# Front attention block: exponentials in pairs of banks, scores over three banks, and small VectorE work moved

**Trace summary.** One profiled execution on the slowest core, in us unless ns is written; L12 is line 12 of the kernel. 1 busy time (PEld: TensorE's weight loads), 2 busy tenths in 40 slices (PEclk: granted clock), 3 DMA queues, 4 the chain that ended last, 5 costly groups with the idle time before them and its releaser, 6 DMA issues. The chain is left out here.

```text
span 874.3 us, 11382 instructions
## 1 busy us (share of the span) xinstructions
PE 803.7 (92%) x3830; PEld 538.3 (62%) x3830; DVE 592.6 (68%) x1049; ACT 347.9 (40%) x594; POOL 237.3 (27%) x301
## 2 busy tenths in 40 slices
PE   7779799999799999998999999998888999999987
PEld 6534444444488877886887446867654666565545
DVE  4775777776668888896556713776466766776563
ACT  2556577778342222223332334321333434334310
POOL 3355355550222222212120011114021322231221
PEclk9988999999999999999999999999999999999999
DMA  8775455512131222215220920003411101110000
GB/s 224 251 222 174 165 181 181 180 37 97 49 104 51 95 94 96 96 56 186 96 96 25 405 106 1 1 1 93 123 53 38 30 20 48 50 37 13 13 13 24
DMA packets 34165, 83.55 MB, mean 96 GB/s; under 512 B 7298, under 2 KB 13188, under 8 KB 31012
## 3 DMA queue, kind: packets, MB, share of 16 engines
q1 hardware_dynamic: 31216, 79.28, 27.5%
q10 hardware_dynamic: 2900, 3.66, 1.4%
HBM read 65.47 MB, written 2.10 MB: 77 GB/s over the span
## 5 line engine op out<-in xcount | busy, mean ns | idle before, releaser
L936 POOL TENSOR_TENSOR RW<-RW,RB 128x1024 f32<-128x1024 f32 (+1 forms) x28 | 54.2, 1939 | 179.4 <-DMA RB<-in_base 170.3
L515 DVE TENSOR_REDUCE mx<-ps 128x4 f32<-128x512 f32 x128 | 83.1, 686 | 26.8 <-PE ps L337 26.5
L454 ACT ACTIVATE PT<-ps 128x512 f32<-128x512 f32 x128 | 73.5, 598 | 44.3 <-PE ps L360 43.5
L990 ACT ACTIVATE WH<-RB 128x1024 fp32r<-128x1024 f32 (+1 forms) x28 | 23.7, 847 | 143.4 <-DVE RB L1004 110.2
L360 PE MATMUL ps<-Q,KB 128*128 128x512 f32 x128 | 70.4, 555 | 8.9 <-DVE rrep L534 7.8
L1035 PE MATMUL ps<-XH,WH 128*128 128x512 f32 x208 | 65.1, 394 | 0.6 <-DVE WLO L1010 0.4
L337 PE MATMUL ps<-KB,Q 96*128 96x512 f32 x128 | 53.5, 433 | 12.3 <-DVE mx L515 8.1
L1035 PE MATMUL ps<-XLO,WH 128*128 128x512 f32 x208 | 64.1, 389 | 0.0
L1035 PE MATMUL ps<-XH,WLO 128*128 128x512 f32 x208 | 64.1, 389 | 0.0
L2112 POOL TENSOR_TENSOR be_var<-be_mv,eps 128x1 f32<-128x1 f32 x40 | 7.8, 195 | 207.2 <-DVE be_mv L1997 207.1
L1010 DVE TENSOR_TENSOR WLO<-RB,WH 128x1024 fp32r<-128x1024 f32 (+1 forms) x28 | 32.2, 1149 | 41.4 <-ACT WH L990 41.4
(11 more groups left out here) (341 smaller groups left out, 1809.6 us busy)
## 6 DMA issues: line engine op xcount, KB each, us to landing
SW<-in_w SPq DMA_DIRECT2D x7, 1536.0 KB, 6.6
SB<-in_base SPq DMA_DIRECT2D x7, 1536.0 KB, 10.4
Q<-QH SPq DMA_DIRECT2D x120, 64.0 KB, 2.0
RW<-in_w SPq DMA_DIRECT2D x14, 512.0 KB, 3.7
RB<-in_base SPq DMA_DIRECT2D x14, 512.0 KB, 4.5
Q<-QL SPq DMA_DIRECT2D x60, 64.0 KB, 2.0
RW<-in_w SPq DMA_DIRECT2D x14, 256.0 KB, 2.9
RB<-in_base SPq DMA_DIRECT2D x14, 256.0 KB, 3.3
```

The lines of the kernel that those rows point to most:

```text
L454: nc.scalar.activation(s.PT[:, j % DEPTH, :], ps[:, 2 + j % 2, :], ACT.Exp, scale=SCALE).then_inc(exp_done, 1)
L515: nc.vector.tensor_reduce(s.mx[:, q, g, 0:HL], ps[:, j % 2, :].rearrange("p (h k) -> p h k", h=HL), AX.X, ALU.max).then_inc(s_taken, 1)
L936: self.nc.gpsimd.tensor_tensor(part(s.RW, first, p), part(s.RW, first, p), part(s.RB, first, p), ALU.subtract).then_inc(self.diff_done, 1)
```

**Timings so far.**

- time, median of 3: 874.43 us (873.42 to 876.59)
- profiled execution, its own time: 877.14 us
- span of the profile: 874.3 us
- PE busy: 803.7 us (92%)
- DVE busy: 592.6 us (68%)
- ACT busy: 347.9 us (40%)
- POOL busy: 237.3 us (27%)
- exponentials of the front block (L454): 128, 73.5 us busy, mean 598 ns, 44.3 us idle before them
- maxima of the front block (L515): 128, 83.1 us busy, mean 686 ns, 26.8 us idle before them
- turned scores (L360): 128, 70.4 us busy, 8.9 us idle before them

**Reference program.**

```python
q = conv1(x, to_q_w, to_q_b)              # x: normalised over its 512 columns
k = conv1(source, to_k_w, to_k_b); v = k
k = jnp.einsum('bdm,mk->bdk', k, proj_k)
v = jnp.einsum('bdm,mk->bdk', v, proj_k)
scores = jnp.einsum('bdhn,bdhk->bhnk', qh, kh) / DH ** 0.5
prob = jax.nn.softmax(scores, axis=-1)
msg = jnp.einsum('bhnk,bdhk->bdhn', prob, vh).reshape(b, D, N)
msg = conv1(msg, merge_w, merge_b)
h = jnp.concatenate([x, msg], axis=1)
h = conv1(h, mlp_w1, mlp_b1)
h = bn_gamma[None, :, None] * (h - bn_mean[None, :, None]) * jax.lax.rsqrt(bn_var + BN_EPS)[None, :, None] + bn_beta[None, :, None]
h = jax.nn.relu(h)
return conv1(h, mlp_w2, mlp_b2)
```

**Change tried.** Two turned scores are now made one after the other into banks 2 and 3, and one exponential of 1024 columns reads both. Plain scores from the fifth on rotate over three banks (6, 0, 1), bank 6 being the one that the queries and the turned maxima also use, and a table `SCORES_IN` says in which step each is issued, instead of a lag of four steps. The normalisation of x for batch b+3 moves in VectorE's program from behind the sums to behind the eighth maximum. Of `dve_fold` only two operations stay behind the thirteenth maximum of the first slot; the other four go behind the sums of that slot.

```diff
-    HL, J, LAG, DEPTH = 4, 16, 4, 12
+    HL, J, DEPTH = 4, 16, 12
+    SCORES_IN = {4: (0,), 5: (1,), 6: (2,), 7: (3,), 8: (4,), 9: (5, 6), 10: (7,), 11: (8,), 12: (9,), 13: (10, 11), 14: (12,), 15: (13,), 16: (14,), 17: (15,)}
...
+    def scores_bank(b, j):
+
+        return (A, 0, 1)[(j - 4) % 3] if j >= 4 and has_before(b, 1) else j % 2
+
...
-        if j >= 2:
+        if j >= 4 and has_before(b, 1):
+            pe.wait_ge(s_taken, b * J + j - 2)
+            if j == 4:
+                pe.wait_ge(qlo_done, min(b + 2, NB))
+        elif j >= 2:
             pe.wait_ge(s_taken, b * J + j - 1)
-        nc.tensor.matmul(ps[:, j % 2, :], Q[0:96, p, g, q * P:(q + 1) * P], KB[0:96, p, g, :], start=True, stop=True).then_inc(s_ready, 1)
+        nc.tensor.matmul(ps[:, scores_bank(b, j), :], Q[0:96, p, g, q * P:(q + 1) * P], KB[0:96, p, g, :], start=True, stop=True).then_inc(s_ready, 1)
...
         if j >= 2:
-            pe.wait_ge(exp_done, b * J + j - 1)
+            pe.wait_ge(exp_done, b * J + j // 2 * 2)
         elif j == 1 and has_before(b, 1):
             pe.wait_ge(rden_done, b)
...
-    def act_exp(act, b, j):
-        act.wait_ge(t_ready, b * J + j + 1)
+    def act_exp(act, b, pair):
+        j = 2 * pair
+        act.wait_ge(t_ready, b * J + j + 2)
...
-        nc.scalar.activation(s.PT[:, j % DEPTH, :], ps[:, 2 + j % 2, :], ACT.Exp, scale=SCALE).then_inc(exp_done, 1)
+        nc.scalar.activation(s.PT[:, j % DEPTH:j % DEPTH + 2, :], ps[:, 2:4, :], ACT.Exp, scale=SCALE).then_inc(exp_done, 2)
...
     def dve_fold(dve):
-
-        link = linked(dve, bn_chain)
+        dve.wait_ge(fold_ready, 1)
+        nc.vector.tensor_tensor(s.bn[:, 4:6], s.cols0[:, 16:18], ps[:, X, 256:258], ALU.add).then_inc(bn_chain, 1)
+        nc.vector.tensor_copy(s.weff[:, :], ps[:, X, 0:256]).then_inc(fold_taken, 1)
+
+    def dve_fold_rest(dve):
         c = s.cols0
-        dve.wait_ge(fold_ready, 1)
         dve.wait_ge(bn_rstd, 1)
-        link(nc.vector.tensor_tensor(s.bn[:, 4:6], c[:, 16:18], ps[:, X, 256:258], ALU.add))
-        nc.vector.tensor_copy(s.weff[:, :], ps[:, X, 0:256]).then_inc(fold_taken, 1)
-        link(nc.vector.tensor_tensor(s.bn[:, 2:4], s.bn[:, 0:2], c[:, 8:10], ALU.mult))
-        link(nc.vector.tensor_tensor(s.bn[:, 6:8], s.bn[:, 4:6], c[:, 12:14], ALU.subtract))
-        link(nc.vector.tensor_tensor(s.bn[:, 8:10], s.bn[:, 6:8], s.bn[:, 2:4], ALU.mult))
-        link(nc.vector.tensor_tensor(s.bn[:, 10:12], s.bn[:, 8:10], c[:, 10:12], ALU.add))
+        nc.vector.tensor_tensor(s.bn[:, 2:4], s.bn[:, 0:2], c[:, 8:10], ALU.mult).then_inc(bn_chain, 1)
...
@@ slot of TensorE
-                for j in range(J + LAG):
-                    if j < J:
+                for j in range(J + 2):
+                    if j < J and j % 2 == 0:
                         pe_turned(pe, b, p, j)
-                    if j >= LAG and next_scores:
-                        pe_scores(pe, b + 1, 1 - p, j - LAG)
+                        pe_turned(pe, b, p, j + 1)
+                    if next_scores:
+                        for n in SCORES_IN.get(j, ()):
+                            pe_scores(pe, b + 1, 1 - p, n)
...
@@ slot of ScalarE
-                    act_exp(act, b, j)
-                    if j == 0 and has_before(b, 1):
+                    if j % 2:
+                        act_exp(act, b, j // 2)
+                    if j == 1 and has_before(b, 1):
                         act_numerators(act, b - 1)
...
@@ slot of VectorE
                     if j == J - 1:
                         dve_sums(dve, b)
-                    if j == J - 1 and has_after(b, 3):
+                        if not has_before(b, 1):
+                            dve_fold_rest(dve)
+                    if j == 7 and has_after(b, 3):
                         nc.vector.tensor_scalar(s.XN[:, b + 3, :], s.X[:, b + 3, :], s.mv[:, b + 3, 0:1], s.rstd[:, b + 3, :], ALU.subtract, ALU.mult).then_inc(xn_made, 1)
```

More of the change, by code:

```diff
@@ L514, in dve_max @@
             dve.wait_ge(max_split, b)
-        nc.vector.tensor_reduce(s.mx[:, q, g, 0:HL], ps[:, j % 2, :].rearrange("p (h k) -> p h k", h=HL), AX.X, ALU.max).then_inc(s_taken, 1)
+        nc.vector.tensor_reduce(s.mx[:, q, g, 0:HL], ps[:, scores_bank(b, j), :].rearrange("p (h k) -> p h k", h=HL), AX.X, ALU.max).then_inc(s_taken, 1)
         if j == J - 1:
@@ L553, in dve_fold @@
     def dve_fold(dve):
-        link = linked(dve, bn_chain)
+        dve.wait_ge(fold_ready, 1)
+        nc.vector.tensor_tensor(s.bn[:, 4:6], s.cols0[:, 16:18], ps[:, X, 256:258], ALU.add).then_inc(bn_chain, 1)
+        nc.vector.tensor_copy(s.weff[:, :], ps[:, X, 0:256]).then_inc(fold_taken, 1)
+    def dve_fold_rest(dve):
         c = s.cols0
-        dve.wait_ge(fold_ready, 1)
         dve.wait_ge(bn_rstd, 1)
-        link(nc.vector.tensor_tensor(s.bn[:, 4:6], c[:, 16:18], ps[:, X, 256:258], ALU.add))
-        nc.vector.tensor_copy(s.weff[:, :], ps[:, X, 0:256]).then_inc(fold_taken, 1)
-        link(nc.vector.tensor_tensor(s.bn[:, 2:4], s.bn[:, 0:2], c[:, 8:10], ALU.mult))
-        link(nc.vector.tensor_tensor(s.bn[:, 6:8], s.bn[:, 4:6], c[:, 12:14], ALU.subtract))
-        link(nc.vector.tensor_tensor(s.bn[:, 8:10], s.bn[:, 6:8], s.bn[:, 2:4], ALU.mult))
-        link(nc.vector.tensor_tensor(s.bn[:, 10:12], s.bn[:, 8:10], c[:, 10:12], ALU.add))
+        nc.vector.tensor_tensor(s.bn[:, 2:4], s.bn[:, 0:2], c[:, 8:10], ALU.mult).then_inc(bn_chain, 1)
+        dve.wait_ge(bn_chain, 2)
+        nc.vector.tensor_tensor(s.bn[:, 6:8], s.bn[:, 4:6], c[:, 12:14], ALU.subtract).then_inc(bn_chain, 1)
+        dve.wait_ge(bn_chain, 3)
+        nc.vector.tensor_tensor(s.bn[:, 8:10], s.bn[:, 6:8], s.bn[:, 2:4], ALU.mult).then_inc(bn_chain, 1)
+        dve.wait_ge(bn_chain, 4)
+        nc.vector.tensor_tensor(s.bn[:, 10:12], s.bn[:, 8:10], c[:, 10:12], ALU.add).then_inc(bn_chain, 1)
     def pool_keys(pool, b, p):
```

**After the run.** The edit cost 1.2% of the run time.

The changed kernel takes 885.71 us (median of 4 runs, 883.48 to 887.91) beside 875.51 us of the kernel before (873.42 to 877.36): ratio 1.0116, 95% interval 1.009 to 1.0142. It is slower by about 10 us. The span of the profiled execution went from 874.3 to 884.9 us.

The account below looks back on a forecast made before the run. Settled front-block slots were taken as bound by TensorE, with little idle time, and ScalarE's tail, ending nearly together. Terms -5.4 - 3 - 1.5 + 4 gave about -6 us, from 874.43 to 869 us, range 863 to 876.

Parts of the forecast that it names:

- the pairs: Front block: exponentials of 1024 columns hold both banks until they end, costing 0.6 us a slot net, about 4 us over seven.
- the normalisation moved away from GpSimd's long operation: In one slot it took 6.57 us beside GpSimd's 6.66 us operation; at the eighth maximum GpSimd is free: minus 5.4 us.
- fold's operations moved: First slot: fold's small operations hold VectorE between maxima, 54.79 to 58.30; behind the sums they cover a wait: minus 3 us.
- a TensorE with a higher clock: TensorE, slow at the next slot's start after the pause of 5.28 us, may give 1.5 us more on average.
- a cycle of 1.9 us: Each pair runs serially: two matmuls and their latency, about 0.8 us, plus a 1.02 us exponential, eight cycles to a slot.
- faster maxima: Settled front-block slots: the tail waits only 0.32 us for the turned maxima, so faster maxima alone give about 0.3 us a slot.
- that tail: ScalarE after a slot's last exponential: 3.7 us of absolute sums, `dens` and the maxima's rows, waiting only 0.32 us.

**Why the prediction was wrong.**

The forecast was 869 us in a range of 863 to 876, faster than before; the kernel takes 885.7 us. It was the sum of four terms: the pairs plus 4 us, the normalisation moved away from GpSimd's long operation minus 5.4, fold's operations moved minus 3, a TensorE with a higher clock minus 1.5.

**The main cause was in none of the terms.** In the second slot VectorE's last small operation of the maxima, the subtraction that splits them into two bf16 parts, took 8.42 us instead of 0.23. Three banks and fewer operations among the maxima let it start while GpSimd still made keys (82.26 to 86.29), and it did not get through before GpSimd had also made the values and a difference of 6.64 us (to 93.73). With the plain scores on two banks again and all else as changed, it began behind the keys and took 0.23 us. The turned maxima, the copy of their rows and the next slot's scores all wait for it: TensorE idled 8.12 us. Its granted clock in the next 7 us averaged 0.63 of full speed, between the chip's levels of 1.2 and 2.4 GHz, and a group of matmuls that took 1.02 to 1.12 us in settled slots took 2.08 us. With one wait added, so that GpSimd begins the keys only behind the split, the subtraction took 0.23 us, the front block 185.64 us instead of 196.95, and the kernel 874.3 us, ratio 0.9959 to before.

The prediction saw that very kind of hold in the kernel before, where the normalisation took 6.57 us beside GpSimd, and counted its end as a gain. A second case lay in what it read as fold's own cost: three of fold's small operations took 0.96 us each while GpSimd made keys, of about 1.0 us each, and 0.16 to 0.17 us behind the sums. In the kernel before:

```profile
54.22 4.03 POOL L574 TENSOR_TENSOR KB<-KP,mask 96x512 fp32r<-96x512 f32 x4 [4.29 <-DMA KP<-SB]
55.30 0.96 DVE L562 TENSOR_TENSOR bn<-bn,cols 128x2 f32<-128x2 f32 x1
56.30 0.96 DVE L563 TENSOR_TENSOR bn<-bn 128x2 f32<-128x2 f32 x1
57.30 0.96 DVE L564 TENSOR_TENSOR bn<-bn,cols 128x2 f32<-128x2 f32 x1
```

The prediction asked whether the normalisation would be free in its new place, and did not ask which other operations of VectorE would now meet GpSimd once the maxima ended earlier. That is the step that failed: the sum put nothing for such a hold, and it cost 11.3 us of the front block, 9.5 in the second slot and 1.8 in the third. The Trainium skill, page "SBUF — State Buffer", section "SBUF: two separate sides", says that a VectorE operation in some of its modes, or one with two inputs in SBUF beside a GpSimd operation that reads SBUF, contends with GpSimd for a shared pair of ports, an exclusive lock: whichever starts first has it for its whole instruction, and the other blocks. The trace agrees that the loser waits: 8.42 us for 64 elements a row. It differs in the length: the longest single GpSimd instruction there was 6.64 us, and the wait outlasted the end of the keys, four more operations and the difference. The measurement decides: this wait spanned several instructions of GpSimd that came without a pause.

**The pairs' price came out right in sum, not in its parts.** The forecast was an exponential of 1.02 us, a cycle of 1.9 us, 2.1 us where TensorE has more to do, faster maxima worth 0.3 us a slot, and a net price of 0.6 us a slot. Measured: 1.024 us, 1.90 to 2.36 us, three banks with single exponentials 0.31 us better than before (21.66 instead of 21.97), and 22.58 us a settled slot, 0.61 above before. In the last two slots the price was 1.3 and 1.4 us. But the last exponential came 1.3 us later in the slot, where 0.5 to 1 was forecast: 0.86 us of that was there before the first pair, which began 3.45 us behind the start of the rows instead of 2.59. And the tail behind the last exponential shrank from 4.72 us to 4.01. The forecast had read that tail as 3.7 us of work and one wait of 0.32; the trace of before holds a second wait, ahead of `dens`, and both are gone in the changed kernel. From the kernel before, the first exponential of the slot whose rows start at 138.28, and its `dens`:

```profile
140.87 0.60 ACT L454 ACTIVATE PT<-ps 128x512 f32<-128x512 f32 x1 [0.72 <-PE ps L360]
...
159.24 0.69 ACT L464 ACTIVATE dens<-ps,halves 128x512 f32<-128x512 f32 x1 [0.31 <-PE ps L373]
```

That the two misses cancel is luck. Against single exponentials on three banks the pairs cost 0.9 us a slot, and with single exponentials, all else as in the changed kernel, the long hold did not come either: 866.0 us, ratio 0.9849.

**The normalisation's term was right, and somewhat small.** With VectorE's moves alone the third slot fell from 28.72 to 21.97 us, 6.75 us where 5.4 were forecast, and the kernel took 869.1 us. TensorE's clock may be part of it: from 96 to 101 us it was 0.73 before and 1.00 with the moves alone.

**Fold's term and the higher clock's did not come as forecast.** With VectorE's moves alone the first two slots together gained 0.35 us, where 3 and 1.5 were forecast, though the granted clock from 58 to 70 us rose from 0.50 to 0.86 (first line before, second line with the moves alone; behind the five busy times stands the clock):

```profile
58.00:70.00 12.00, 9.18 (x25) 4.13 (x25) 5.89 (x12) 4.93 (x6) 5.51 (x6) 0.50 1.02 343
58.00:70.00 12.00, 8.15 (x28) 4.76 (x28) 6.16 (x14) 4.72 (x6) 4.93 (x6) 0.86 1.04 319
```

An earlier end of the first slot meets the next wait: the second one stood for the packed copies of the queries, ScalarE for 4.09 us with the moves alone and for 5.27 us in the changed kernel:

```profile
69.39 0.69 ACT L437 ACTIVATE QH<-ps,cols 128x512 fp32r<-128x512 f32 x1 [5.27 <-DMA Q<-QL]
```

In the changed kernel the first slot was 6.4 us shorter, 30.26 to 23.85, but 1.7 us of that is its later start (33.92 instead of 32.22 us) while the loads of x landed when they did before. With the long hold taken out, both slots together took 51.04 us instead of 55.37; all but 0.35 of these 4.3 us came only together with the pairs, the three banks and the new order of issue.

**The account of the front block**, from slot sums, in one order of the steps: 191.25 us before; VectorE's moves -7.1 (184.18, measured alone); three banks and the new order of issue -5.3 (178.88); the keys' wait -0.4 (178.47); the pairs +7.2 (185.64, keys waiting in both); the long hold +11.3 (196.95). Without the hold the front block is 5.6 us shorter than before, close to the forecast's sum of -6 us, but by terms that miss in both directions: fold and the clock gave almost nothing of their 4.5 us, and pairs, banks and order cost 1.5 us instead of 4. By the times the kernel without the hold gained 0.8 to 6.3 us.

**What stays open.** The front block of the changed kernel's profiled execution is 5.7 us longer than before's, and its span 10.6 us: 1.7 us lie ahead of the front block's first slot and 3.2 us behind its last, where the change touches nothing. Behind the front block the kernels' profiled executions differ by as much without order: 650.8 us before, 654.0 changed, 646.5 to 652.1 in the others here. The times say 7.9 to 12.4 us slower, so 2 us or more of it are not placed. Nor is it settled why the subtraction got through at the end of one of the keys' operations in most slots (1.0 us) and missed it in one; it began 0.13 us behind the start of the keys' last operation in the held slot, 0.13 us with single exponentials, where it got through, and 0.20 us in settled slots. Whether the pairs are needed for the long hold, or only happened to meet it, is not shown.

**To carry to other kernels.**

When a change makes a stage end earlier, list the small operations of VectorE at its end and see what GpSimd does at the new time: one with both inputs in SBUF was held here until GpSimd's whole run was over, and if a chain hangs on it, a wait that starts GpSimd's work behind it is cheap (here one line gained some 11 us where the hold was, and cost nothing that could be measured where it was not). Merging two instructions that had a buffer each saves their fixed cost and takes away the overlap that the two buffers gave: 0.17 us saved by each pair on ScalarE (2 x 0.597 - 1.024), and still about 1 us lost in each settled slot. Measure parts of a change one by one: here VectorE's moves alone (0.9914) and everything but the pairs (0.9849) were both better than the whole (1.0116).

**What the runs showed of the hardware.**

- A tensor-tensor operation of 128x64 elements with both inputs in SBUF took 0.22 to 0.23 us with GpSimd idle or between short operations, 0.96 to 1.04 us when it began during one of the keys' four operations and got through at that operation's end, and 8.42 us in the one slot where it did not. In the changed kernel's first slot it got through at the end of the third of the four (began 56.29, ended 57.28, keys until 58.20), so GpSimd need not pause for that. With the plain scores on two banks the cast ahead of it took 0.93 us instead of 0.20, until the keys ended. Reductions out of PSUM ran beside the same GpSimd work in their usual 0.65 to 0.69 us.
- ScalarE's exponential of 512 columns took 0.597 us and of 1024 columns 1.024 us, out of two neighbouring PSUM banks.
- TensorE's granted clock averaged 0.72 over the 9 us in which it was nearly idle and 0.63 over the 7 us behind, and 1.00 in a settled slot (windows of the changed kernel: us, busy us (x) for PE, PEld, DVE, ACT, POOL, PEclk, DMA share, GB/s):

```profile
85.00:94.00 9.00, 0.88 (x10) 0.13 (x3) 8.93 (x4) 2.19 (x5) 8.73 (x7) 0.72 0.61 179
94.00:101.00 7.00, 6.69 (x17) 3.37 (x16) 3.19 (x6) 3.14 (x3) 0.00 (x0) 0.63 0.73 308
141.50:164.30 22.80, 21.13 (x96) 10.55 (x94) 17.37 (x30) 16.55 (x20) 12.63 (x15) 1.00 0.50 176
```
